# Routed experts on tokens sorted by expert, instead of every expert on every token

## The chip, the core and the metric

One core of a Trainium2 chip runs the whole decoder layer in one launch. The metric is the time of the device in microseconds (us). The kernel before takes 927.76 us, the median of three runs (923.64 to 933.13).

## The reference

Three blocks, each on a layer norm and with a residual: self-attention (4 x 256 tokens of width 256), cross-attention with 16 heads on 1601 context rows of width 64, and a mixture of experts. Only the last is changed:

```python
logits = x @ gate_w.T                       # x: 1024 x 256, 16 experts
scores = softmax(logits)
topk_w, topk_idx = top_k(scores, 2)
combine = sum(one_hot(topk_idx, 16) * topk_w[..., None], axis=1)
gu = einsum('th,ehj->etj', x, w_gate_up)    # 16 x 1024 x 352
h = silu(gu[..., :176]) * gu[..., 176:]
y = einsum('eti,eih,te->th', h, w_down, combine)
gs = x @ shared_gate_up                     # 1024 x 704
y = y + (silu(gs[:, :352]) * gs[:, 352:]) @ shared_down
```

Each token needs two experts of 16. The reference computes all 16 and multiplies 14 of them by zero.

## The kernel before

Every engine's program is written out by hand, with semaphores between the engines. `ps` is PSUM, eight banks of 512 fp32 columns; `big` and `arr` are large SBUF tensors that are cut into named parts and used again in later stages; `arr` is of type fp32r, `big` of fp32.

The first 640 us are attention. Its main loop runs over 16 groups (`G`), each with 13 tiles of keys (`scores`, L450 and L459; `context`, L471). For each group SyncE moves four single rows, of 2 KB in all four together, from `mrow` to `mneg` (L393). TensorE waits for them on `s_mq` in the first tile of the group, before the matmul on L459. `max_rows` on VectorE (L1240, L1241) makes `mrow` of the next group a few us before that group begins. All DMAs are issued by SyncE, on one queue, in the order of the program; between the groups' rows that queue also has the next context (L381) and, once, the tables `rank` and `gate` (L352).

The last part begins with the output projection (L702), the layer norm, the transposes of the tokens (L713) and their split into a high and a low fp32r half (`xhi`, `xlo`), as well as the router (L724, L788 and the chain of small VectorE operations L1444 to L1471). The feed-forward then treats the shared expert and the 16 routed experts as one hidden layer, cut into 25 chunks of 128 hidden units: 3 shared ones (`NS`) and 22 routed ones (`NE`). Each chunk runs in two halves of 512 tokens. For a half, `gate_up` does 12 matmuls of 512 columns (L734), `combine_rows` one matmul that spreads the router's weights over the hidden units (L746, routed chunks only), and `down` 12 matmuls of 256 columns (L758), each as three products of high and low halves. ScalarE applies SiLU (L1007) and makes the high halves (L1021, and L994 for the weights), VectorE multiplies (L1399, L1407) and makes the low halves (L1419), GpSimd makes the weights' low half (L1159). Chunks 4 to 23 are a hardware loop (`Fori`). The results stay in banks 0 to 3 to the end. `down` of half n runs behind `gate_up` of half n + 1, so the vector work of a half lies beside TensorE's next one. At the end VectorE adds the residual (L1495), and four DMAs write the output (L413).

## Time and profile before

| | us |
|---|---|
| median of three runs | 927.76 |
| profiled execution, its own time | 924.38 |
| its span, first to last instruction | 922.6 |
| TensorE busy | 893.3 (97%) |
| VectorE busy | 521.0 (56%) |
| ScalarE busy | 485.9 (53%) |
| GpSimd busy | 322.3 (35%) |

In the profile PE is TensorE's matmuls and PEld its weight loads, which lie beside them; DVE is VectorE, ACT ScalarE, POOL GpSimd, SP SyncE, and SPq is SyncE's queue of DMAs. A matmul on fp32 operands stands in the trace as two records, one on fp32r operands and a transpose as one. Busy shares are averages over stages; what a stage is worth is read from the stretch it fills.

### The profile page before, as it was taken

The page shows a single profiled execution, that of the slowest core. Times are in us where ns is not written, and L with a number is a line of the kernel's source. Part 1 is how long each engine was busy: PE and PEld are TensorE (multiplying, and loading weights), DVE is VectorE, ACT ScalarE, POOL GpSimd, SP SyncE. Part 2 cuts the span into 40 slices and gives each one's busy share as a digit, 9 for nine tenths or more (in the row PEclk, how much of TensorE's full clock was granted, in tenths as well). Part 3 has the DMA queues.
Part 4 walks back from the last instruction along what each step waited for, and adds up shares of the span by engine and source line. Part 5 has one row for each costly group of instructions (what it writes and reads, how often), then busy time and mean ns, then how long its engine had stood idle before and what let it go on. Part 6 is the DMA issues. An engine that isn't in the chain of part 4 may idle for free.

```text
span 922.6 us, 13496 instructions
## 1 busy us (share of the span) xinstructions
PE 893.3 (97%) x4816; PEld 546.0 (59%) x4816; DVE 521.0 (56%) x1047; ACT 485.9 (53%) x646; POOL 322.3 (35%) x163
## 2 busy tenths in 40 slices
PE   6999999999999999999999999999999999999997
PEld 3676544454554554554455445444877778777776
DVE  3455446766666776676676666556454444444444
ACT  3335565667666676666667666665143333333332
POOL 0500037632557533476343353346012121121210
PEclk9999799999999999999999999999999999999999
DMA  9220000000000000000000000000111111111111
GB/s 291 97 92 1 1 20 5 1 1 1 20 1 1 1 1 1 20 1 1 1 1 1 1 2 1 1 1 1 40 40 57 44 40 60 40 52 47 40 40 45
DMA packets 8884, 25.74 MB, mean 28 GB/s; under 512 B 1440, under 2 KB 1952, under 8 KB 8736
## 3 DMA queue, kind: packets, MB, share of 16 engines
q1 hardware_dynamic: 8832, 25.06, 8.2%
q8 instruction: 31, 0.51, 0.2%
q14 instruction: 21, 0.17, 0.1%
HBM read 23.87 MB, written 1.05 MB: 27 GB/s over the span
## 4 chain that ended last, share of the span: by engine, by line
PE 89%; DVE 4%; issue 3%; ACT 2%; DMA 1%; SPq 0%; DVEq 0%; ACTq 0%
PE ps L471 20%; PE ps L734 15%; PE ps L450 15%; PE ps L510 10%; PE ps L758 8%; PE ps L484 4%; PE ps L702 3%; DVE big L1233 2%; PE ps L746 2%; PE ps L615 2%; PE ps L428 2%; PE ps L524 2%; ACT big L864 1%; PE ps L569 1%; PE ps L624 1%
## 5 line engine op out<-in xcount | busy, mean ns | idle before, releaser
L864 ACT ACTIVATE big<-ps 128x1024 f32<-128x1024 f32 (+1 forms) x208 | 212.0, 1023 | 98.6 <-PE ps L450 83.6
L471 PE MATMUL ps<-big,kvn 128*64 128x512 f32 (+1 forms) x832 | 203.0, 606 | 0.0
L1134 POOL TENSOR_TENSOR big<-big 128x1024 f32<-128x1024 f32 x64 | 157.5, 2461 | 101.6 <-ACT big L864 101.4
L450 PE MATMUL ps<-arr 64*128 64x512 f32 (+1 forms) x1248 | 170.4, 398 | 0.9 <-ACT Bo_sb L957 0.9
L1256 DVE TENSOR_TENSOR big<-big 128x1024 f32<-128x1024 f32 (+1 forms) x80 | 115.7, 1447 | 60.9 <-ACT big L864 60.8
L877 ACT ACTIVATE big<-ps 128x836 f32<-128x836 f32 x128 | 110.8, 866 | 71.3 <-PE ps L510 70.6
L510 PEld LDWEIGHTS ps<-arr 64*128 64x128 f32 x512 | 67.2, 186 | 137.2 <-issue 49.9
L510 PE MATMUL ps<-arr 64*128 64x418 f32 x512 | 135.9, 436 | 11.4 <-DVE mxs L1233 7.5
L734 PE MATMUL ps<-arr 128*128 128x512 f32 x600 | 146.1, 392 | 0.3 <-issue 0.2
L450 PEld LDWEIGHTS ps<-arr 64*128 64x128 f32 (+1 forms) x1248 | 111.3, 181 | 32.4 <-issue 6.5
L1233 DVE CUSTOM_DVE_ANT_0 big<-ps,big,mxs 128x418 f32<-128x418 f32 x128 | 78.4, 650 | 80.5 <-PE ps L510 80.5
L734 PEld LDWEIGHTS ps<-arr 128*128 128x128 f32 x600 | 109.5, 188 | 21.6 <-issue 0.4
L1159 POOL TENSOR_TENSOR arr<-big,arr 128x768 fp32r<-128x768 f32 x25 | 46.0, 1841 | 203.1 <-ACT arr L994 203.1
L471 PEld LDWEIGHTS ps<-big,kvn 128*64 128x64 f32 (+1 forms) x832 | 49.8, 136 | 82.1 <-issue 62.6
L1233 DVE CUSTOM_DVE_ANT_0 big<-ps,big 128x418 f32<-128x418 f32 x128 | 70.5, 588 | 49.2 <-PE ps L510 49.2
L1131 POOL TENSOR_TENSOR big<-big 128x1024 f32<-128x1024 f32 x16 | 38.3, 2392 | 147.9 <-ACT big L864 127.5
L758 PE MATMUL ps<-arr 128*128 128x256 f32 x600 | 84.1, 289 | 1.7 <-DVE arr L1419 1.0
L1021 ACT ACTIVATE arr<-big 128x512 fp32r<-128x512 f32 x46 | 29.1, 632 | 105.4 <-DVE big L1407 102.1
L758 PEld LDWEIGHTS ps<-arr 128*128 128x128 f32 x600 | 74.4, 189 | 13.3 <-issue 11.9
L1399 DVE TENSOR_TENSOR big<-big,ps 128x512 f32<-128x512 f32 x46 | 31.6, 687 | 85.7 <-PE ps L734 85.7
L1419 DVE TENSOR_TENSOR arr<-big,arr 128x512 fp32r<-128x512 f32 x46 | 31.9, 693 | 32.2 <-ACT arr L1021 31.4
L1007 ACT ACTIVATE big<-ps 128x512 f32<-128x512 f32 x46 | 27.6, 600 | 38.6 <-PE ps L734 38.6
(146 smaller groups left out, 817.3 us busy)
## 6 DMA issues: line engine op xcount, KB each, us to landing
big<-in_ffw SPq DMA_DIRECT2D x25, 448.0 KB, 3.2
big<-in_wq SPq DMA_DIRECT2D x4, 512.0 KB, 14.5
big<-in_wo SPq DMA_DIRECT2D x4, 512.0 KB, 5.6
kraw<-in_ctxk SPq DMA_DIRECT2D x4, 416.0 KB, 3.3
big<-in_wkcq SPq DMA_DIRECT2D x4, 384.0 KB, 13.7
x_sb<-in_x SPq DMA_DIRECT2D x2, 512.0 KB, 7.3
arr<-mrow SPq DMA_DIRECT2D x64, 2.0 KB
out<-x_sb SPq DMA_DIRECT2D x4, 256.0 KB, 2.2
```

The source lines that it names most:

```text
L450: last = mm(ps[0:m, bank + half, :], w[rows, b % 2, at], q[rows, g % 3, :], start=kt < 2 and w is dhi and q is qhi, stop=kt >= 2 and q is ...
L471: last = mm(ps[64 * r:64 * r + 64, 4, :], kvn[0:m, (g // UNITS) % 2, kt, 0, :], probs[0:m, n % 4, r * 512:r * 512 + 512], start=kt == 0, s ...
L510: last = mm(ps[:, max_bank(r) + half, 0:CW], qhi[rows, g % 3, t * P:(t + 1) * P], keys[rows, b % 2, at], start=True, stop=True)
L734: last = mm(ps[:, bank, :], w[:, slot, at:at + P], a[:, k, tok], start=m == 0, stop=m == len(terms) - 1)
L758: last = mm(o, a[:, parity, t * P:(t + 1) * P], w[:, slot, at:at + D], start=first and m == 0 and tile % 2 == 0, stop=final and m == 2, sk ...
L864: acts(probs[0:m, n % 4, :].rearrange("p (h q) -> p h q", h=2), ps[0:m, bank:bank + 2, :], ACT.Exp).then_inc(s_exp, 1)
L877: acts(above[beside(r)][:, :, :], ps[:, max_bank(r):max_bank(r) + 2, 0:CW], ACT.Relu).then_inc(s_above, 1)
L1131: nc.gpsimd.tensor_tensor(accP, probs[:, (n - 2) % 4, :], probs[:, n % 4, :], ALU.add).then_inc(s_addP, 1)
L1134: nc.gpsimd.tensor_tensor(accP, accP, probs[:, n % 4, :], ALU.add).then_inc(s_addP, 1)
L1159: nc.gpsimd.tensor_tensor(wlo[:, slot, 0:FW - P], wring[:, slot, 0:FW - P], whi[:, slot, 0:FW - P].bitcast(f32), ALU.subtract).then_inc(s_ ...
L1233: V.tensor_tensor_reduce(out=a, in0=ps[:, max_bank(r) + half, 0:CW], in1=a, scale=1.0, scalar=before, op0=ALU.add, op1=ALU.max, accum_out= ...
L1256: V.tensor_tensor(a[0:m], a[0:m], probs[0:m, n % 4, :], ALU.add).then_inc(s_addD, 1)
```

## The change

The shared expert stays as it was, as 3 chunks. The 22 routed chunks, their `combine_rows`, and the loop around them are gone. In their place:

- The tokens are sorted by expert. The router's result becomes, for each token and each of its two choices, a slot in a list in which each expert's tokens begin at a multiple of 128. Nine matmuls of triangular or constant ones count (L880 to L883 of the changed kernel), a chain on VectorE adds up and places. The list has 31 tiles of 128 slots (the most that 2048 entries in 16 groups can need), and all 31 are always worked through.
- `xs` and `ys` are tensors in DRAM of 31 x 128 rows of 1 KB. `xs` is filled with zeros (one DMA of 3968 rows) on SyncE's queue, before the rows `mneg` of the second group. GpSimd then writes the tokens to their slots with 16 indirect DMAs of 128 rows.
- For each tile i: SyncE loads 128 rows of `xs`; TensorE transposes them (2), multiplies by the gate and up weights of the tile's expert (2 matmuls of 352 columns), transposes the hidden rows (2) and multiplies by the down weights (2 matmuls of 256 columns). These matmuls are on fp32 operands. The expert's number comes from `owner` in SBUF into a register, from which the weights' address is made. ScalarE copies the transposed tokens, applies SiLU and copies the result; VectorE multiplies and copies the transposed hidden rows; SyncE stores 128 rows to `ys`. Three tiles are in flight.
- When all rows are stored, GpSimd fetches each token's two rows with 16 indirect DMAs, and VectorE adds them with the router's weights to the residual.
- The weights of all 16 experts (each 128 x 1216 fp32, 608 KB) now lie in SBUF, so there are 16 loads of them: 5 before the rows of groups 2 to 6 (counted from 0, so the second group is 1), 8 after the attention, 3 after the output projection. The three shared chunks and the router's tables are loaded during the attention, too. To make room, some scratch moved to other tensors.

```diff
+IK = I // 2
+EW = 2 * KD * I + 2 * D
+CHOICES = 2
+TILES = (CHOICES * T + E * (P - 1)) // P
+STEPS = T // P
+RING = 4
+LATE = TT * E + 2 * P + E * E + STEPS + TILES
...
+        wraw = (Af[:, 0:FW], Af[:, FW:2 * FW], kf[:, 0:FW])
...
+        WAT = 4608
+        W = part(WAT, WAT + E * EW, a=E)
+        xg = part(0, RING * D, a=RING)
+        yo = part(1024, 1024 + RING * D, a=RING)
+        xT = big[:, 2048:2560].rearrange("p (s k n) -> p s k n", s=2, k=KD)
+        gated = part(2560, 2560 + 2 * I, a=2)
+        hid = part(2912, 2912 + 2 * I, a=2)
+        hidT = big[0:IK, 3264:3776].rearrange("p (s k n) -> p s k n", s=2, k=2)
+        yg = part(WAT, WAT + CHOICES * TT * D, a=CHOICES * TT)
+        xs = nc.dram_tensor("xs", (TILES * P, D), f32).ap()
+        ys = nc.dram_tensor("ys", (TILES * P, D), f32).ap()
...
                 if n == 1:
-                    load("rank", rank[:, :, :], consts[:, P:2 * P].rearrange("p (t e) -> p t e", t=TT))
-                    load("gate", gate_sb[:, :], gate)
+                    sp.wait_ge(s_zero, 1)
+                    sp.dma_start(xs.rearrange("(i p) d -> p i d", p=P),
+                                 zeros.rearrange("p (o d) -> p o d", o=1).broadcast_to([P, TILES, D])).then_inc(s_zeroed, 16)
+                if 2 <= n < 7:
+                    load_expert(9 + n)
+                if n == G - 4:
+                    sp.wait_ge(s_kraw, B)
+                    load("late", lc, lateconsts)
+                    load("gate", gate_sb, gate)
+                    sp.dma_start(wraw[2], ffw[2]).then_inc(ld_ffw[2], 16)
+                if n == G - 1:
+                    sp.wait_ge(s_qp, G)
+                    for c in range(2):
+                        sp.dma_start(wraw[c], ffw[c]).then_inc(ld_ffw[c], 16)
...
+            sp.wait_ge(s_sum, G)
+            sp.wait_ge(s_zeroed, 16)
+            sp.wait_ge(s_mrd, 2 * ROUNDS * G)
+            for e in range(3, 11):
+                load_expert(e)
+            sp.wait_ge(s_o2, 4)
+            for e in range(3):
+                load_expert(e)
+            def load_tokens(i):
+                if i >= RING:
+                    sp.wait_ge(s_xt, i - RING + 1)
+                sp.dma_start(xg[:, i % RING, :], xs[i * P:(i + 1) * P, :]).then_inc(ld_xg[i % RING], 16)
+            def store_rows(i):
+                sp.wait_ge(s_yc, i + 1)
+                sp.dma_start(ys[i * P:(i + 1) * P, :], yo[:, i % RING, :]).then_inc(st_y[i % RING], 16)
+            sp.wait_ge(s_xs, 16 * CHOICES * TT)
+            for i in range(RING):
+                load_tokens(i)
+            for i in range(TILES):
+                if i + RING < TILES:
+                    load_tokens(i + RING)
+                store_rows(i)
...
+            arrived(pe, "late")
+            pe.wait_ge(s_taken, 1)
+            pe.wait_ge(s_hu, 3)
+            both = rt[:, 5].rearrange("p t e -> p (t e)")
+            mm(ps[:, 5, 0:TT * E], above_diag, both, start=True, stop=False, skip_group_check=True)
+            for t in range(1, TT):
+                mm(ps[:, 5, t * E:TT * E], ones, both[:, 0:(TT - t) * E], start=False, stop=t == TT - 1, skip_group_check=True)
+            mm(ps[:, 5, TT * E:2 * TT * E], ones, both, start=False, stop=True, skip_group_check=True).then_inc(s_count, 1)
             pe.wait_ge(s_whi, 3)
             pe.wait_ge(s_wlo, 3)
-            gate_up(4, 0, 0)
+            pe.wait_ge(s_silu, 4)
+            product(0, 2, 0, 4)
+            pe.wait_ge(s_hu, 4)
+            pe.wait_ge(s_place, 1)
+            product(1, 2, 0, 5)
             down(3, 1, 1, 1)
-            gate_up(5, 0, 1)
-            pe.wait_ge(s_silu, 4)
-            pe.wait_ge(s_hu, 4)
-            pe.wait_ge(s_comb, 1)
-            for half in range(2):
-                for t in range(4):
-                    last = nc.tensor.transpose(ps[0:CROWS, 6 + half, t * P:(t + 1) * P], comb[:, 4 * half + t, :].bitcast(f32),
+            gate_up(5, 2, 1)
+            down(4, 2, 0, 0)
+            down(5, 2, 1, 1)
...
+            def tokens_up(i):
+                pe.wait_ge(ld_xg[i % RING], 16 * (i // RING + 1))
+                if i < 2:
+                    pe.wait_ge(s_x3, 2)
+                else:
+                    pe.wait_ge(s_xc, i - 1)
+                for k in range(KD):
+                    last = nc.tensor.transpose(ps[:, i % 2, k * P:(k + 1) * P], xg[:, i % RING, k * P:(k + 1) * P], ident[:, :])
+                last.then_inc(s_xt, 1)
+            def hidden_up(i):
+                pe.wait_ge(s_h, i + 1)
+                if i < 2:
+                    pe.wait_ge(s_silu, NH)
+                    pe.wait_ge(s_hu, NH)
+                else:
+                    pe.wait_ge(s_htc, i - 1)
+                for k in range(2):
+                    last = nc.tensor.transpose(ps[0:IK, 4 + i % 2, k * P:(k + 1) * P], hid[:, i % 2, k * IK:(k + 1) * IK],
                                                ident[:, :])
-                last.then_inc(s_ct, 1)
-            down(4, 0, 0, 0)
-            pe.wait_ge(s_ctc, 2)
-            half_chunks(3, 1, first=True)
-            with pe.Fori(0, PAIRS) as i:
-                for slot in range(2):
-                    half_chunks(i * 2 + 4 + slot, slot)
-            half_chunks(NF - 1, 0)
-            down(NH - 1, 0, 1, 1, final=True)
+                last.then_inc(s_ht, 1)
+            def expert_gate_up(i, expert):
+                if i == 0:
+                    pe.wait_ge(ld_w, 16 * E)
+                pe.wait_ge(s_xc, i + 1)
+                if i < 2:
+                    pe.wait_ge(s_x3, 4)
+                else:
+                    pe.wait_ge(s_h, i - 1)
+                for k in range(KD):
+                    w = W[:, bass.ds(expert, 1), k * 2 * I:(k + 1) * 2 * I].rearrange("p o n -> p (o n)")
+                    last = mm(ps[:, 2 + i % 2, 0:2 * I], xT[:, i % 2, k, :], w, start=k == 0, stop=k == KD - 1)
+                last.then_inc(s_gu, 1)
+            def expert_down(i, expert):
+                pe.wait_ge(s_htc, i + 1)
+                if i >= 2:
+                    pe.wait_ge(s_yc, i - 1)
+                for k in range(2):
+                    w = W[0:IK, bass.ds(expert, 1), KD * 2 * I + k * D:KD * 2 * I + (k + 1) * D]
+                    last = mm(ps[:, 6 + i % 2, 0:D], hidT[:, i % 2, k, :], w.rearrange("p o n -> p (o n)"), start=k == 0, stop=k == 1)
+                last.then_inc(s_yd, 1)
+            pe.wait_ge(s_owner, 1)
+            of_tile = {}
+            for i in range(TILES + 2):
+                if i < TILES:
+                    of_tile[i] = pe.value_load(owner[0:1, i:i + 1], min_val=0, max_val=E - 1)
+                    tokens_up(i)
+                if i >= 2:
+                    hidden_up(i - 2)
+                if 1 <= i <= TILES:
+                    expert_gate_up(i - 1, of_tile[i - 1])
+                if i >= 2:
+                    expert_down(i - 2, of_tile[i - 2])
...
+            def tokens_copied(i):
+                act.wait_ge(s_xt, i + 1)
+                if i >= 2:
+                    act.wait_ge(s_gu, i - 1)
+                acts(xT[:, i % 2, :, :], ps[:, i % 2, 0:KD * P].rearrange("p (k n) -> p k n", k=KD), ACT.Copy).then_inc(s_xc, 1)
+            def expert_silu(i):
+                act.wait_ge(s_gu, i + 1)
+                if i >= 2:
+                    act.wait_ge(s_h, i - 1)
+                acts(gated[:, i % 2, :], ps[:, 2 + i % 2, 0:I], ACT.Silu).then_inc(s_sg, 1)
+            def rows_copied(i):
+                act.wait_ge(s_yd, i + 1)
+                if i >= RING:
+                    act.wait_ge(st_y[i % RING], 16 * (i // RING))
+                acts(yo[:, i % RING, :], ps[:, 6 + i % 2, 0:D], ACT.Copy).then_inc(s_yc, 1)
+            for i in range(TILES + 2):
+                if i < TILES:
+                    tokens_copied(i)
+                if 1 <= i <= TILES:
+                    expert_silu(i - 1)
+                if i >= 2:
+                    rows_copied(i - 2)
...
-            nc.gpsimd.memset(ones64, 1.0).then_inc(s_const, 1)
+            nc.gpsimd.memset(zeros, 0.0).then_inc(s_zero, 1)
...
+            def at_slot(c, t):
+                return bass.IndirectOffsetOnAxis(ap=idx[:, c * TT + t:c * TT + t + 1], axis=0)
+            pool.wait_ge(s_zeroed, 16)
+            pool.wait_ge(s_slot, 1)
+            for t in range(TT):
+                for c in range(CHOICES):
+                    pool.indirect_dma_start(xs, at_slot(c, t), xn[:, t // 4, t % 4, :], None).then_inc(s_xs, 16)
+            for i in range(RING):
+                pool.wait_ge(st_y[i], 16 * len(range(i, TILES, RING)))
+            for t in range(TT):
+                for c in range(CHOICES):
+                    pool.indirect_dma_start(yg[:, c * TT + t, :], None, ys, at_slot(c, t)).then_inc(ld_yg[t], 16)
...
+            dve.wait_ge(s_count, 1)
+            link(V.reduce_sum(members, ps[:, 5, TT * E:2 * TT * E].rearrange("p (t e) -> p e t", t=TT), AX.X))
+            link(V.tensor_tensor(full, over(members, 2, [P, E, STEPS]), over(steps, 1, [P, E, STEPS]), ALU.is_gt))
+            link(V.reduce_sum(parts, full, AX.X))
+            link(V.tensor_tensor(table[:, :, :], earlier, over(parts, 1, [P, E, E]), ALU.mult))
+            link(V.reduce_sum(base, table[:, :, :], AX.X))
+            V.tensor_tensor(place[:, :, :], ps[:, 5, 0:TT * E].rearrange("p (t e) -> p t e", t=TT), over(base, 1, [P, TT, E]),
+                            ALU.add).then_inc(s_place, 1)
+            dve.wait_ge(s_place, 1)
+            for c in range(CHOICES):
+                link(V.tensor_tensor(placed[:, :, :], taken[:, c], place[:, :, :], ALU.mult))
+                link(V.reduce_sum(slots[:, c, :], placed[:, :, :], AX.X))
+            V.tensor_copy(idx[:, :], slots[:, :, :].rearrange("p c t -> p (c t)")).then_inc(s_slot, 1)
+            link(V.scalar_tensor_tensor(out=through, in0=base, scalar=1.0 / P, in1=parts, op0=ALU.mult, op1=ALU.add))
+            link(V.tensor_tensor(passed, over(through[0:1], 1, [1, TILES, E]), over(tiles[0:1], 2, [1, TILES, E]), ALU.is_le))
+            link(V.reduce_sum(ranked, passed, AX.X))
+            V.tensor_scalar(owner[:, :], ranked, float(E - 1), None, ALU.min).then_inc(s_owner, 1)
...
+            def expert_times_up(i):
+                dve.wait_ge(s_sg, i + 1)
+                if i >= 2:
+                    dve.wait_ge(s_ht, i - 1)
+                V.tensor_tensor(hid[:, i % 2, :], gated[:, i % 2, :], ps[:, 2 + i % 2, I:2 * I], ALU.mult).then_inc(s_h, 1)
+            def hidden_copied(i):
+                dve.wait_ge(s_ht, i + 1)
+                if i >= 2:
+                    dve.wait_ge(s_yd, i - 1)
+                V.tensor_copy(hidT[:, i % 2, :, :], ps[0:IK, 4 + i % 2, 0:2 * P].rearrange("p (k n) -> p k n", k=2)).then_inc(s_htc, 1)
+            for i in range(TILES + 2):
+                if i >= 2:
+                    hidden_copied(i - 2)
+                if 1 <= i <= TILES:
+                    expert_times_up(i - 1)
+            for t in range(TT):
+                dve.wait_ge(ld_yg[t], 16 * CHOICES)
+                for c in range(CHOICES):
+                    ins = V.scalar_tensor_tensor(out=x_sb[:, t, :], in0=yg[:, c * TT + t, :], scalar=rs[:, 3 + c, t:t + 1],
+                                                 in1=x_sb[:, t, :], op0=ALU.mult, op1=ALU.add)
+                    if c == 0:
+                        link(ins)
+                ins.then_inc(s_fin, 1)
```

On SyncE, around the rows of the first groups, there stands before:

```order
L393 DMA arr<-mrow 1x4x128 x3
L381 DMA kraw<-in_ctxk 128x832 [waits s_kraw]
L352 DMA big<-in_consts 128x128 [waits s_sc,s_mrow]
L352 DMA big<-in_gate 128x32
L393 DMA arr<-mrow 1x4x128 x4
L393 DMA arr<-mrow 1x4x128 [waits s_sc,s_mrow]
L393 DMA arr<-mrow 1x4x128 x3
```

and in the changed kernel:

```order
L463 DMA arr<-mrow 1x4x128 x3
L439 DMA kraw<-in_ctxk 128x832 [waits s_kraw]
L447 DMA xs<-big 128x31x256 [waits s_zero,s_sc,s_mrow]
L463 DMA arr<-mrow 1x4x128 x4
L433 DMA big<-in_experts 128x1216 [waits s_sc,s_mrow]
L463 DMA arr<-mrow 1x4x128 x4
```

The zero fill of `xs` stands where two small tables stood, in front of the second group's rows; an expert's weights stand in front of the third group's.

On TensorE, from the third `down` on (`down` of half 2), there stands before:

```order
L758 MATMUL ps<-arr 128x256 x12
L734 MATMUL ps<-arr 128x512 x12
L758 MATMUL ps<-arr 128x256 x12
L734 MATMUL ps<-arr 128x512 x12
L822 MATMUL ps<-ident,arr 48x128 x8
L758 MATMUL ps<-arr 128x256 x12
L734 MATMUL ps<-arr 128x512 x12
L746 MATMUL ps<-arr 128x512
L758 MATMUL ps<-arr 128x256 x12
```

and in the changed kernel, with the counts first and the last products of the shared expert behind them:

```order
L832 MATMUL ps<-arr 128x256 x12
L880 MATMUL ps<-dkv,kcos 128x128
L882 MATMUL ps<-dkv,kcos 128x112
...
L882 MATMUL ps<-dkv,kcos 128x16
L883 MATMUL ps<-dkv,kcos 128x128
L815 MATMUL ps<-arr 128x512 x12
L832 MATMUL ps<-arr 128x256 x12
L815 MATMUL ps<-arr 128x512 x12
L832 MATMUL ps<-arr 128x256 x24
L946 TENSOR_LOAD owner
```

The counts wait for the router's choices, and the remaining shared work stands behind them.

One tile of the routed experts on TensorE, 29 times between the first and the last two:

```order
L946 TENSOR_LOAD owner
L946 ISA x2
L904 MATMUL ps<-ident,big 128x128 x2
L916 MATMUL ps<-ident,big 88x128 x2
L930 ISA
L930 MATMUL ps<-big 128x352
L930 ISA
L930 MATMUL ps<-big 128x352
L939 ISA
L939 MATMUL ps<-big 128x256
L939 ISA
L939 MATMUL ps<-big 128x256
```

L904 is of tile i, L930 of tile i - 1, L916 and L939 of tile i - 2; TENSOR_LOAD fetches the expert's number, ISA sets registers.

## Rows read from the trace of the kernel before

**Rows 1.** The page: engines' busy time, and shares of the chain that ended last.

```profile
PE 893.3 (97%) x4816; PEld 546.0 (59%) x4816; DVE 521.0 (56%) x1047; ACT 485.9 (53%) x646; POOL 322.3 (35%) x163
...
PE 89%; DVE 4%; issue 3%; ACT 2%; DMA 1%; SPq 0%; DVEq 0%; ACTq 0%
```

**Rows 2.** Busy time by stretch: us, then each engine, PEclk, DMA share, GB/s.

```profile
core 0: us, PE busy (x) PEld busy (x) DVE busy (x) ACT busy (x) POOL busy (x), PEclk, DMA share, GB/s
0.00:643.00 643.00, 620.29 (x3396) 328.88 (x3396) 395.02 (x829) 391.04 (x502) 274.62 (x137) 0.99 0.06 20
...
705.00:916.00 211.00, 210.99 (x1100) 166.30 (x1100) 90.34 (x131) 72.87 (x109) 38.71 (x21) 1.00 0.13 42
```

**Rows 3.** Chain of waits, 705 to 716 us: start, us, what.

```profile
707.84 0.43 PE ps L746
708.26 1.62 PE ps L758 x12
709.88 2.75 PE ps L734 x12
```

**Rows 4.** Chain of waits, from 640 us on.

```profile
643.38 7.10 PE ps L702 x32
...
665.50 0.87 PE ps L713 x8
...
697.99 1.66 PE ps L758 x12
```

**Rows 5.** Timeline of SyncE's queue and TensorE, 146 to 156 us: start, us, instruction.

```profile
147.82 0.33 SPq L352 DMA_DIRECT2D big<-in_consts  x1
...
148.68 2.43 SPq L393 DMA_DIRECT2D arr<-mrow  x4
...
153.81 0.40 PE L459 MATMUL ps<-arr 64*128 64x512 f32 x2
```

**Rows 6.** Timeline of SyncE's queue, then TensorE's L459, 170 to 200 us.

```profile
181.21 2.42 SPq L393 DMA_DIRECT2D arr<-mrow  x4
...
L459 PE MATMUL ps<-arr x4: 390/391/394, 188.3 to 189.2; 64*128 64x512 f32 x4
```

**Rows 7.** DMAs by line: times, KB each, median us from issue to landing.

```profile
big<-in_ffw SPq DMA_DIRECT2D x25, 448.0 KB, 3.2
...
out<-x_sb SPq DMA_DIRECT2D x4, 256.0 KB, 2.2
...
big<-in_consts SPq DMA_DIRECT2D x1, 64.0 KB, 1.8
bqk_sb<-in_bqk SPq DMA_DIRECT2D x1, 2.0 KB, 8.3
```

**Rows 8.** Busy time and DMA rate (last column) in the first 23 us.

```profile
0.00:23.00 23.00, 13.98 (x44) 8.60 (x45) 7.99 (x34) 7.77 (x15) 1.55 (x9) 1.00 0.91 291
```

**Rows 9.** Groups of instructions from 650 us on: busy, mean ns, idle before.

```profile
L1399 DVE TENSOR_TENSOR big<-big,ps 128x512 f32<-128x512 f32 x46 | 31.6, 687 | 85.7 <-PE ps L734 85.7
...
L1007 ACT ACTIVATE big<-ps 128x512 f32<-128x512 f32 x46 | 27.6, 600 | 38.6 <-PE ps L734 38.6
...
L1139 POOL TENSOR_TENSOR big<-big 128x512 f32<-128x512 f32 x1 | 1.3, 1269 | 10.9 <-DVE big L1267 10.9
```

**Rows 10.** Timeline of VectorE, 694 to 700 us.

```profile
696.04 0.29 DVE L1462 TENSOR_TENSOR big<-big 128x128 f32<-128x128 f32 x1
```

**Rows 11.** Busy time and granted clock (third column from the end) by stretch.

```profile
105.00:106.00 1.00, 1.00 (x10) 0.99 (x10) 0.13 (x1) 0.84 (x2) 0.00 (x0) 0.96 0.00 0
106.00:119.00 13.00, 11.49 (x41) 5.91 (x40) 6.86 (x22) 5.06 (x8) 0.00 (x0) 0.50 0.00 1
...
922.00:923.00 1.00, 0.00 (x0) 0.00 (x0) 0.00 (x0) 0.00 (x0) 0.00 (x0) 0.50 0.00 0
```

**Rows 12.** Chain of waits at the very end.

```profile
916.99 1.68 PE ps L758 x12
...
918.70 0.69 DVE x_sb L1495
```

More of the change, by code:

```diff
@@ new lines, in build @@
+        ones = lc[:, 256:384]
+        earlier = lc[:, 384:640].rearrange("p (e f) -> p e f", e=E)
+        steps = lc[:, 640:640 + STEPS]
+        tiles = lc[:, 640 + STEPS:640 + STEPS + TILES]
+        gate_sb = cf[:, 704:704 + KD * E]
+        rs = cf[:, 736:784].rearrange("p (a t) -> p a t", a=6)
+        members = cf[:, 784:800]
+        parts = cf[:, 800:816]
+        base = cf[:, 816:832]
+        through = cf[:, 832:848]
+        slots = cf[:, 848:864].rearrange("p (c t) -> p c t", c=CHOICES)
@@ L1535 @@
     A = np.asarray
-    cos, sin, sel, consts = _tables()
+    cos, sin, consts, late = _tables()
     gu = A(L0_ffn_w_gate_up)
```

292 lines of the change are left out of this document (126 added, 166 removed).

## The prediction

> **What bounds the kernel now.** The page first: TensorE is busy for 97% of the span and makes 89% of the chain that ended last [rows 1]. By stretches, the attention holds 643 us with TensorE busy for 620, and from 705 to 916 us it is busy for 210.99 of 211 us at full clock [rows 2]. That second stretch is the routed experts; the chain there repeats three pieces, L746 0.43, L758 1.62 and L734 2.75 us, 4.79 us from one half-chunk to the next [rows 3]. 44 half-chunks make 210.8 us, all of it TensorE's, with nothing waited for. In the attention TensorE also waits for SyncE's queue: the second group's four rows are issued from 148.68 us for 2.43 us, and the matmul that needs them, L459, starts at 153.81 [rows 5]. The whole forecast is read from three things: what replaces the 4.79 us, what stands in front of the four rows, and what the new passages through DRAM cost where TensorE has nothing else to do.
>
> **Removed.** 44 x 4.79 = 210.8 us on TensorE, the whole path. The vector work removed with it lay beside it (L1399 idle 85.7 us waiting for TensorE [rows 9]) and gives nothing of its own.
>
> **TensorE's new work.** The price of fp32 operands comes from L702: 16 matmuls of 256 columns, 32 records, take 7.10 us [rows 4], so 1.73 ns per column, where L734's fp32r takes 2.75 us for 12 x 512, or 0.45 ns. A tile has 2 x 352 + 2 x 256 = 1216 columns, 2.11 us, and four transposes at 0.87 / 8 = 0.11 us [rows 4], 0.44 us: 2.55 us. Half-chunks become tiles, and 31 x 2.55 = 79 us stand against 210.8.
>
> What a tile takes beyond that: the hidden rows' transpose waits for SiLU and the product behind `gate_up`. L1007 takes 600 ns and L1399 687 for 512 columns [rows 9]; 176 columns are less, say 0.35 and 0.35, with gaps some 0.9 us, and TensorE has 0.88 us of `down` and 0.22 of transposes to do meanwhile. That is just covered. The load ring is four deep, and a load of two tiles ahead has some 5 us for its 128 KB, which by the 64 KB in 1.8 us and the 256 KB in 2.2 [rows 7] take about 2. Not covered by any row is TENSOR_LOAD with the register moves in front of each tile. Below: nothing, since the array still works on the `down` ahead of it. Above: a read's 1.8 us for every tile. I take 0.45, near the lower end, because TensorE's loop, which also moves registers, shows no idle at all [rows 2]. **A tile is 3.0 us**, bounds 2.55 and 4.35. The Trainium skill, in "DMA: Bandwidth & Descriptors", under latency and other measured facts, puts a floor of about 600 ns under such a load; with that all exposed a tile would be 3.15 us and the sum 5 us more. No row here shows it.
>
> **The way into the tiles.** The router's choices are ready when L1462 ends, at 696.3 us [rows 10]. The counts are nine fp32 matmuls with 704 columns, 1.2 us; eleven small VectorE operations at 0.32 us (0.29 and a gap [rows 10]), 3.6 us; with hand-overs the slots stand at **702 us**. Then GpSimd issues 16 indirect DMAs. No row shows one. Below: SyncE's issue, 2.42 / 4 = 0.6 us [rows 6]. Above: each waits for its own landing, 0.6 + 2.2 = 2.8 us with the 2.2 us of the output's stores [rows 7]. I take **1.4 us**, by the nearest row of GpSimd's own, a pass over 512 columns in 1.27 us [rows 9]: 22.4 us, and 2.2 until the last lands, 726.6. SyncE's first load of a tile, 0.5 + 1.8 us: **728.9**. The rest of the shared expert, 5.5 us of `gate_up` and 4.9 of `down` (three at 1.62 [rows 3]) plus the waits between them, ends at about 712 and lies beside this; so TensorE stands still for about 17 us, which the 4.79 us pieces never let it do.
>
> **The tiles and the way out.** 31 x 3.0 = 93, and 4 for filling and draining three stages: 825.9. Copy, issue and store of the last tile 0.4 + 0.4 + 2.2: 828.9. Sixteen gathers at 1.4 and a landing: 853.5. The last addition 0.7 (L1495 [rows 12]), issue and store of the output 0.7 + 2.2: **857.1**, where before the span ends at 922.6. The weights' 11 late loads, 11 x 0.62 = 6.8 MB at 291 GB/s [rows 8], take 24 us from about 651 and are in by 682, long before use.
>
> **The zero fill.** It writes 4.06 MB (31 x 128 rows of 1 KB) on SyncE's queue, and the second group's rows are behind it. At 291 GB/s [rows 8] that is 14 us. Does a small transfer wait for the large one ahead of it? `bqk`, 2 KB, issued at the start behind six loads (L352 and L355), landed only after 8.3 us, while 64 KB alone take 1.8 [rows 7]. So the four rows land at about 147.8 + 0.4 + 14 + 2.4 + 1.8 = 166.4 if their issue is held back, 164.0 if not, and TensorE wants them at 153.8: 10 to 13 us of standstill in a stretch where it has no slack. **12 us** with some half-clock time behind it. Bounds 0 (the DMA engines take the rows beside it) and 25 (half the rate, for pieces of 1 KB). The five experts' loads before groups 2 to 6, 608 KB each, by the 448 KB in 3.2 us [rows 7] about 3.8 us, delay rows that are issued 7.1 us before their use (181.21 and 188.3 [rows 6]) and need some 2.4 + 1.8: nothing. What covers them is this slack of 3 us; if it is gone, each costs a us or two. The same goes for the 0.8 MB in front of groups 12 and 15 (counted from 0). The scratch moved elsewhere costs nothing.
>
> After a standstill the clock is low: 0.50 in the last us of the span, with TensorE idle since 918.7 [rows 11, 12]. The first tiles then run at 1.2 GHz; 2 us.
>
> **Sum.** 857.1 + 12 + 2 = 871 us of span, and with the 1.8 us between span and time, **873 us**, 5.6% under the profiled 924.38. That execution lies 0.4% under the median of the runs, 927.76.
>
> **Rivals.**
>
> *The clock does not hold in the tiles; slower than before.* From 106 to 119 us the granted clock was 0.50, although TensorE was counted busy for 11.49 of 13 us, with short waits between small matmuls and transposes [rows 11]. So waits of a fraction of a us can be enough, and a tile has four hand-overs and many transposes. At 1.2 GHz the 2.55 us are 5.1, with the 0.45 us 5.55: 31 x 2.55 = 79 us more, 952 us. It decides from about 4.6 us a tile on, where 31 x 1.6 eats the 50 us of gain; register loads of 1.8 us with anything else exposed would come to the same place. For it: that stretch. Against it: fp32 columns stream for 2.1 of 3 us, and the attention's loop, with its waits, keeps 0.99 [rows 2]. 13%. The Trainium skill, "TensorE: Matmul & The Clock Gate", has it under a second HAM failure mode: short idle times between groups of matmuls that change banks let the clock swing between its levels. By that rule, the trace agrees around 106 us and disagrees in the attention.
>
> *The indirect DMAs run one after another*, 2.8 us each: 32 x 1.4 = 45 us more, 918 us, no change. For it: the program leaves only 2048 bytes of scratch for such DMAs (`dynamic_dma_scratch_size`). Against it: nothing in the program waits between them. 15%.
>
> *The zero fill stalls nothing*: 14 us less, 859 us. For it: small transfers may pass beside large ones; against it, `bqk`. 12%.
>
> That the change does not do what it says is no case: all 31 tiles run whatever the routing, so the work on TensorE is fixed by the program.
>
> **Chances.** Forecast, with tile and DMA prices inside 2.7 to 3.4 and 0.9 to 2.0 us: 55%, 848 to 900. The rivals as given, 13, 15 and 12%; the remaining 5% is a pile-up beyond 940. Range: 848 (both prices at their low ends, 9 and 16 us less) to 940, which takes in the serial DMAs and leaves out the half clock and that rest. About 1% is what a measurement of this kernel can tell from no change, here 9 us. Faster takes the forecast, the cheap fill and 3 of the 15: 70%. Same takes 10 of the 15. Slower takes the clock, the pile-up and the last 2: 20%.
>
> **What would show it.** In the changed trace: TensorE idle before the second group's L540, ending with the rows' landing (10 to 13 us); a PE gap of some 17 us from about 724 us on; GpSimd's queue with 16 DMAs at 1.4 us, twice; tiles 3.0 us apart, with PEclk 1.00 after the first ones; nothing idle at groups 2 to 6. Tiles over 4.6 us, or DMAs over 2.9, make the forecast wrong.

## The result

The changed kernel takes 852.86 us, median of 4 runs (851.39 to 861.53), against 926.57 us (923.64 to 933.13, 4 runs) of the kernel before on the same chip: 0.9215 of its time, 95% interval 0.9135 to 0.9295. The forecast was 873 us, with a range of 848 to 940. Its direction and its mechanism hold. It is 20 us too high, and most of that is one term.

### The profile page after: what moved, and what is told of

It reads as the page before. It is cut to its first block, busy times and chain, and to the rows that moved or that the text cites. A ratio compares the mean times of both kernels' runs of the same rounds, so it can differ in the third digit from the quotient of the medians.

```text
span 849.2 us, 11676 instructions
## 1 busy us (share of the span) xinstructions
PE 767.5 (90%) x4098; PEld 442.3 (52%) x4098; DVE 464.3 (55%) x1004; ACT 441.4 (52%) x627; POOL 313.0 (37%) x174
## 4 chain that ended last, share of the span: by engine, by line
PE 80%; issue 5%; DVE 5%; POOL 3%; DMA 2%; ACT 2%; SPq 1%; POOLq 0%; ACTq 0%; DVEq 0%
PE ps L552 21%; PE ps L531 16%; PE ps L591 11%; PE ps L930 5%; PE ps L565 4%; PE ps L783 3%; PE ps L939 3%; DVE big L1370 3%; PE ps L696 2%; PE ps L509 2%; POOL xs L1299 2%; PE ps L605 2%; POOL big L1304 2%; PE ps L650 1%; ACT big L985 1%
## 5 line engine op out<-in xcount | busy, mean ns | idle before, releaser
L531 PE MATMUL ps<-arr 64*128 64x512 f32 (+1 forms) x1248 | 172.4, 402 | 0.9 <-ACT Bo_sb L1078 0.9
L531 PEld LDWEIGHTS ps<-arr 64*128 64x128 f32 (+1 forms) x1248 | 112.9, 183 | 32.6 <-issue 6.5
L1304 POOL DMA_INDIRECT big<-ys,idx x16 | 15.2, 950 | 92.6 <-DMA ys<-big 88.1
L930 PE MATMUL ps<-big 128*128 x124 | 43.3, 473 | 0.0
L1634 DVE TENSOR_TENSOR big<-big,ps 128x176 f32<-128x176 f32 x31 | 10.5, 338 | 54.9 <-ACT big L1179 54.9
L565 PE MATMUL ps<-hT,A_sb 128*128 128x256 f32 x128 | 35.7, 403 | 0.0
L939 PE MATMUL ps<-big 88*128 x124 | 32.0, 379 | 0.6 <-DVE big L1640 0.6
L904 PE MATMUL ps<-ident,big 128*128 128x128 f32 x62 | 12.7, 288 | 18.4 <-DMA big<-xs 18.3
L1267 POOL TENSOR_TENSOR big<-xn 128x512 f32<-128x512 f32 x16 | 21.5, 1347 | 19.1 <-DVE xn L1404 19.1
L783 PE MATMUL ps<-Bo_sb,big 128*128 128x256 f32 x128 | 28.3, 381 | 0.0
## 6 DMA issues: line engine op xcount, KB each, us to landing
xs<-big SPq DMA_DIRECT2D x1, 3968.0 KB, 14.5
```

Of the source, the lines that this page charges most:

```text
L531: last = mm(ps[0:m, bank + half, :], w[rows, b % 2, at], q[rows, g % 3, :], start=kt < 2 and w is dhi and q is qhi, stop=kt >= 2 and q is ...
L565: last = mm(ps[:, 5, t * S:(t + 1) * S], A_sb[:, k, u * 256 + t * P:u * 256 + (t + 1) * P], hT[:, k, b * S:(b + 1) * S], start=k == 0, sto ...
L783: last = mm(ps[:, i, t2 * D:(t2 + 1) * D], ctxn[:, UNITS * i + u, t * S + t2 * P:t * S + (t2 + 1) * P], Bo_sb[:, p8, :], start=p8 == 0, st ...
L930: last = mm(ps[:, 2 + i % 2, 0:2 * I], xT[:, i % 2, k, :], w, start=k == 0, stop=k == KD - 1)
L939: last = mm(ps[:, 6 + i % 2, 0:D], hidT[:, i % 2, k, :], w.rearrange("p o n -> p (o n)"), start=k == 0, stop=k == 1)
```

## The profile after

The profiled execution took 851.39 us, with a span of 849.2 us (before: 924.38 and 922.6). The page's busy times and shares of the chain, which answer to [rows 1]:

```profile
PE 767.5 (90%) x4098; PEld 442.3 (52%) x4098; DVE 464.3 (55%) x1004; ACT 441.4 (52%) x627; POOL 313.0 (37%) x174
...
PE 80%; issue 5%; DVE 5%; POOL 3%; DMA 2%; ACT 2%; SPq 1%; POOLq 0%; ACTq 0%; DVEq 0%
```

TensorE lost 126 us of work, but the span only 73: 52 us of the work taken away came back as time in which TensorE stands still. The chain says for whom: GpSimd and the DMAs have 5% of it where the DMAs had 1% and GpSimd nothing.

The next view is busy time by stretch, with the columns of [rows 2]; the third from the end is the granted clock, as a share of full speed. The cuts are the end of the attention (654), the slots (712), the first tile (739 to 745), the last tile (820) and the end.

```profile
0.00:654.00 654.00, 624.50 (x3397) 330.87 (x3398) 395.24 (x829) 391.28 (x503) 275.15 (x138) 0.98 0.10 33
...
712.00:739.00 27.00, 8.08 (x52) 7.08 (x50) 7.20 (x15) 1.86 (x3) 15.93 (x16) 0.71 0.25 87
739.00:745.00 6.00, 5.31 (x15) 2.90 (x16) 0.76 (x2) 1.47 (x4) 0.00 (x0) 0.60 0.25 74
745.00:820.00 75.00, 74.40 (x357) 56.45 (x356) 22.76 (x60) 28.82 (x88) 0.00 (x0) 1.00 0.32 97
820.00:849.00 29.00, 0.80 (x4) 0.37 (x2) 7.75 (x16) 0.38 (x1) 15.21 (x16) 0.54 0.39 118
```

Three stretches differ from the kernel before. The attention holds 11 us more than the 643 of [rows 2]. In front of the tiles and behind them TensorE is idle for 19 and 28 us, while GpSimd issues 16 DMAs each time. And from 745 to 820 us it is busy for 74.40 of 75 us at full clock.

TensorE's waits (line, who ended the wait: sum, times, longest) name the two long gaps:

```profile
PE ps L904 <- DMA big<-xs: 18.3, 1, 18.3
...
PE ps L540 <- DMA arr<-mrow: 7.7, 1, 7.7
```

L904 is the first transpose of the first tile, L540 the second group's matmul that needs its four rows.

**The wait behind the zero fill**, in the chain of waits (start, us, what) around 150 us:

```profile
147.77 7.26 SPq L463
...
157.73 3.40 DMA arr<-mrow
...
161.18 0.80 PE ps L540 x2
```

The rows' first issue is held in SyncE's queue for 7.26 us; the four take 11.23 us together, where they took 2.43 [rows 5]. L540 starts at 161.18 instead of 153.81 and then runs at half clock (0.80 us for two where `before` has 0.40). Together the attention ends 10.5 us later, at 653.8 (the start of the output projection, L783) against 643.38 [rows 4].

**The way into the tiles**, in the chain; the step before the first row here is the fourteenth scatter:

```profile
731.38 2.11 issue
733.50 0.97 POOL xs L1299
...
734.77 2.40 DMA xs<-xn,idx
...
737.19 2.02 DMA big<-xs
...
739.25 0.69 PE ps L904 x2
...
740.68 2.62 PE ps L930 x4
```

A scatter is 0.96 us on GpSimd and 0.30 until the next, with one gap of 2.11 us in front of the fifteenth. The first tile runs at half clock: L930 takes 2.62 us.

**A tile**, later in the same chain:

```profile
752.01 1.19 PE ps L930 x4
753.20 0.86 PE ps L939 x4
754.06 0.22 PE ps L904 x2
754.28 0.22 PE ps L916 x2
754.50 1.19 PE ps L930 x4
```

From L930 to L930 it is 2.49 us: `gate_up`, `down`, and two pairs of transposes. There is no piece between them, so nothing is waited for, the TENSOR_LOAD included. This stands where 4.79 us for a half-chunk stood [rows 3].

**The way out**: 16 gathers, the first at 823.80, then

```profile
841.38 0.94 POOL big L1304
...
842.63 3.02 DMA big<-ys,idx
...
845.68 0.49 DVE x_sb L1651
```

## The experiments

Twelve kernels ran. All times of runs are medians, and each ratio is to the kernel before, timed beside it, with its 95% interval. Since a median of one kernel moves by about 1%, the stages of the traces decide wherever an effect is small. The stages are: attention end; from there to the slots (L1615's start); to the first L904; the tiles, from there to the start of the last matmul of L939; to the first gather (L1304); to the end. "Attention end" is the start of the output projection.

```
                   attn end  slots  1st tile  tiles  gather   end    span
after                653.8    58.6    26.8     81.2    3.4   25.4   849.2
fill late            652.8    59.5    26.7     81.6    3.4   25.3   849.3
fill on ScalarE      646.0    58.5    26.9     81.2    3.3   25.4   841.3
constant expert      655.1    58.6    26.9     80.8    3.4   25.2   850.0
scratch 4096         654.9    58.5    25.2     81.8    3.4   25.4   849.2
half the scatters    661.1    58.5    15.1     81.4    3.4   25.2   844.7
half sums            654.6    58.5    27.0     66.0    3.4   25.2   834.7
 and constant        653.8    58.5    27.0     61.3    3.4   25.4   829.4
kept busy            659.5    58.6    26.7     81.0    3.3   25.2   854.3
counts early         653.8    57.4    29.0     81.0    3.4   25.3   849.9
three edits          644.6    56.1    25.3     81.5    3.4   25.3   836.2
24 tiles             656.5    58.6    27.0     63.7    3.3   25.5   834.6
before               643.3                                       922.6
before + fill        654.0                                       933.2
```

The first column also carries a disturbance that has nothing to do with the edits. A stretch of half clock near the start, 13 us long in `before` [rows 11], starts before 100 us and lasts until about 125 in some executions. The kernel with the late fill is one; these rows answer to [rows 11]:

```profile
106.00:119.00 13.00, 13.00 (x51) 8.71 (x50) 4.87 (x14) 6.29 (x10) 0.00 (x0) 0.50 0.01 1
...
119.00:125.00 6.00, 5.25 (x20) 2.38 (x21) 2.84 (x9) 1.74 (x3) 0.00 (x0) 0.50 0.00 0
```

It was long in the traces with the late fill, half the scatters, kept busy and 24 tiles, and adds 5 to 8 us to their attention, by comparison with the traces that have the same code there and the short stretch.

### The zero fill: where it stands in the queue

Late: the fill is issued behind the second group's rows instead of ahead of them.

```
-                if n == 1:
-                    sp.wait_ge(s_zero, 1)
-                    sp.dma_start(xs..., zeros...).then_inc(s_zeroed, 16)
                 ... the group's loads and its four rows ...
+                if n == 1:
+                    (the same three lines)
```

> The zero fill of xs is issued behind the second group's four rows instead of in front of them; nothing else. My theory (the rows queue behind the 4.06 MB on the same queue): the 7.66 us of idle before L540 go, and so do the us at half clock behind it; attention ends about 10.5 us earlier and the time falls from 852.9 to about 842. Rival (the fill takes bandwidth, wherever it stands, or the rows of the third group or other loads are hit instead): an idle time of several us turns up elsewhere in TensorE's attention, and less than 3 us are gained.

845.37 us, 0.9118 (0.9079 to 0.9156), 7.5 us under the changed kernel where about 10.5 were expected. The wait at L540 is not among TensorE's waits at all. Its trace's attention end says little, because its long stretch at half clock hides the gain: the traced execution took 851.12 us at a mean granted clock of 0.948, while the two at 0.960 and 0.963 took 842.38 and 842.94, the expected time. The kernel with three edits below, which places the fill alike, ends the attention at 644.6, 9.2 us earlier than `after`.

On ScalarE's queue: the same fill, issued by ScalarE in the first group. SyncE waits for its end before it issues the third group's loads.

```
+                    if g == 0 and k == 5:
+                        act.wait_ge(s_zero, 1)
+                        nc.scalar.dma_start(xs..., zeros...).then_inc(s_zeroed, 16)
...
+                if n == 2:
+                    sp.wait_ge(s_zeroed, 16)
```

> The zero fill is issued by ScalarE, on its own DMA queue, at the same point of the first group, so that it runs at the same time as the rows but not in front of them. If what held the rows was their place in one queue, they pass: idle before L540 under 3 us, time about 843 to 845. If it was the DMA engines being full for the 14.5 us of the fill, the idle time stays near 7 us and the time near 853.

844.85 us, 0.9124 (0.9099 to 0.915), as expected. The same bytes in as long a time (14.8 us) beside the rows instead of ahead of them in their queue. ScalarE issues the fill at 150.06 us, 0.2 us behind the first row's issue and ahead of the other three, so it lasts until 164.9; the rows have landed at 157.47. Its chain of waits:

```profile
149.87 0.57 SPq L461
...
151.81 5.66 DMA arr<-mrow
...
157.51 0.51 PE ps L538 x2
```

An issue takes 0.57 us again instead of 7.26. The landing takes 5.66 us, beside the fill, and TensorE waits 1.4 us instead of 7.7. So it is the order in one queue that costs, and only a little the bytes. This is how the Trainium skill has it, in "DMA: Bandwidth & Descriptors", section on queues, rings and completion order: a DMA engine goes round between the queue rows that have work for it, packet by packet. The trace agrees: the group's 2 KB pass the 4 MB of the fill when it is in another queue row, and wait for it in their own.

The fill alone, in the kernel before the change:

```
+                    sp.wait_ge(s_zero, 1)
+                    sp.dma_start(xs..., zeros...).then_inc(s_zeroed, 16)
                     load("rank", ...)
```

> The kernel before the change, with one thing added: the 4 MB of zeros written to DRAM on SyncE's queue ahead of the second group's rows, where the changed kernel has it. Its output does not depend on it. Theory (the fill costs what the changed trace shows, 7.7 us of waiting and 3.4 of half clock, in the attention): 926.6 + 11 = 938 us, 934 to 941. Rival (the 10.5 us by which the attention ends later in the changed kernel come from other things in it, such as the larger weights' loads or the moved buffers): less than 930 us.

935.11 us (935.0 to 940.68), 1.0103 (1.0063 to 1.0143). By the trace 10.7 us later at the end of the attention (654.0 for 643.3) and 10.6 in the span; by the medians 7.8, and the time lies in the range expected. Its wait:

```profile
PE ps L468 <- DMA arr<-mrow: 8.1, 1, 8.1
```

So the fill alone costs as much as the whole 10.5 us of the changed kernel, and nothing is left for the larger weights' loads, as forecast.

### A tile: register, sums, number

Constant expert: no register is loaded, so the tiles do not follow the routing.

```
-                    of_tile[i] = pe.value_load(owner[0:1, i:i + 1], min_val=0, max_val=E - 1)
+                    of_tile[i] = i // 2
```

> The expert of tile i is the constant i // 2 instead of a number loaded into a register, so TENSOR_LOAD and the register moves of all 31 tiles are gone; the routing is left out of the tiles' products and the output is another one. My theory now (TensorE's sequencer runs ahead of the array, the tile is 2.49 us of matmuls and transposes alone): tiles stay at 2.49 us and the time at 853, within 2 us. Rival (each load costs the 0.45 us that the prediction gave it, and the arithmetic was otherwise too dear): tiles of about 2.05 us, 14 us less.

852.24 us, 0.9214 (0.9175 to 0.9253); tiles 80.8 us for 81.2, and still 2.49 us from one L930 to the next. The load and the moves of 31 tiles cost some 0.4 us together.

Half sums: each contraction has one of its two halves, so the products are incomplete.

```
-                for k in range(KD):
+                for k in range(1):
-                for k in range(2):
+                for k in range(1):
```

> Each tile's gate, up and down products use only the first half of their sum: one matmul of 352 and one of 256 columns instead of two of each; half of the contraction is left out. TensorE's work per tile falls from 2.49 to about 1.47 us. Theory (TensorE's columns bound the tile, and the chain matmul, SiLU, product, transpose is just covered): tiles of about 1.6 us, set by 0.6 of matmul, 0.76 to the product's end and 0.22 of transpose; 31 x 0.9 = 28 us less, time about 826. Rival (loads and stores of the tiles' rows, or ScalarE, already stand right behind): tiles stay above 2.1 us and less than 12 us are gained.

837.63 us, 0.9065 (0.9018 to 0.9113). The time was expected at 826, with tiles of 1.6 us. The tiles fall to 66.0 us, about 2.05 us each: halving the columns gives 15.2 us of the 31 x 1.02 = 32 that they hold. In the chain a small piece of "issue" appears, which the full kernel doesn't have:

```profile
762.02 0.41 PE ps L904 x2
762.43 0.22 PE ps L916 x2
762.65 0.72 PE ps L930 x2
763.37 0.58 PE ps L939 x2
763.95 0.10 issue
```

Half sums and constant expert together, the two edits above in one kernel:

> The changed kernel with half of both sums over the contraction left out in the tiles, and in addition the expert of a tile taken as a constant in place of the loaded register, so neither routing nor products are whole. With half the sums alone a tile takes 2.05 us where its records hold about 1.6. Theory (what is left is the hand-over through ScalarE and VectorE and the records themselves, not the load of the register): the tile stays at 2.0 to 2.05 us. Rival (the register load and the moves in front of each tile show as soon as the array has less to do): the tile falls to 1.6 to 1.75 us, 10 us over 31 tiles.

831.47 us, one run. The tiles fall to 61.3 us, 1.79 us each in the chain:

```profile
760.52 0.22 PE ps L904 x2
760.74 0.36 PE ps L916 x2
761.10 0.59 PE ps L930 x2
761.70 0.62 PE ps L939 x2
762.32 0.22 PE ps L904 x2
```

Here my theory fell and the rival came near, though neither met it. The register is part of the floor: taking it out gives 4.7 us over the tiles, 0.15 each, and 0.26 in a steady one. The same edit gives 0.4 us in all where the sums are whole. Something else shows as well once the tiles are this short: TensorE stands still twice, 0.8 us in all, for a load of rows from `xs` that took about 3 us. Between 745 and 800 us, L939's weight loads wait for VectorE's copy of the hidden rows (L1640) 29 times, 13.8 us in all, so the hand-over is in the remaining 1.79 us. How much of it that makes is not told apart: the matmuls' ends are modelled, and in this chain L916 is longer than in `after` for the same columns (0.36 us for 0.22), and L939 longer than half (0.62 of 0.86).

24 tiles of slots in place of 31, which these inputs fill but others would not:

```
-TILES = (CHOICES * T + E * (P - 1)) // P
+TILES = 24
```

> The changed kernel with 24 tiles of slots in place of 31: these inputs fill just 24, so the sum is the whole one for them, but it would not be for every routing. Theory (each tile is 2.49 us of TensorE and nothing else is tied to their number but the zero fill): 7 x 2.49 = 17.4 us less, and 1 to 2 us less of waiting behind a fill that is 0.9 MB smaller: 834 us, 831 to 838. Rival (loads and stores of tiles or the gather set the pace in part, and the time does not follow the number): over 842 us.

834.26 us (831.02 to 836.7), 0.8984 (0.8949 to 0.902). The tiles take 63.7 us, 17.5 less for seven fewer: 2.50 us each, so their time goes with their number, at the 2.49 us of the chain. The wait at L540 is 5.0 us for 7.7, behind a fill 0.9 MB smaller.

### The indirect DMAs and the gap in front of the tiles

Scratch of 4096 bytes:

```
-    nc = bacc.Bacc("TRN2", ..., dynamic_dma_scratch_size=2048)
+    nc = bacc.Bacc("TRN2", ..., dynamic_dma_scratch_size=4096)
```

> Only the scratch for software DMAs is 4096 bytes instead of 2048. In the changed kernel GpSimd stands still for 2.11 us before its 15th scatter, and for 0.30 before every other. Theory: the descriptors of 14 DMAs fill the ring, and the 15th waits for room; with twice the ring that gap becomes 0.30 us, and 1.8 us are gained, since the scatters are on the path. Rival: the gap has another cause (a fetch of instructions, the landing of the first DMAs) and stays, with no gain.

850.43 us, 0.9191 (0.9147 to 0.9236), which the runs don't tell from `after`. The traces do. GpSimd's idle time in front of its scatters, for `after`:

```profile
L1299 POOL DMA_INDIRECT xs<-xn,idx x16: 957/961/1265, 713.4 to 734.8; - x16
...
  issue: 6.4, 15
```

and with 4096 bytes:

```profile
L1299 POOL DMA_INDIRECT xs<-xn,idx x16: 956/960/1291, 714.5 to 734.0; - x16
...
  issue: 4.6, 15
```

The gap in front of the fifteenth is gone and the first tile comes 1.6 us earlier. The other gaps stay at 0.30 us and the DMAs at 0.96. The scratch stops GpSimd once in 16, and is not what sets the rate of the others.

Half the scatters: those of the second choice are left out, so half the tokens' slots stay zero; SyncE waits for eight instead of 16.

```
-                for c in range(CHOICES):
+                for c in range(1):
```

> Only the tokens' first choice is scattered, 8 indirect DMAs instead of 16; the second choice's rows of xs stay zero, so half of the routed work is left out of the output while every tile is still worked through. Theory (each scatter is 1.27 us on the path, TensorE idle meanwhile): 8 x 1.27 and the 1.8 us of the long gap less, 12 us, time about 841, TensorE's idle time before the first tile down from 18.3 to about 6 us. Rival (the scatters overlap with each other's landing or with the owner's chain): under 6 us.

840.02 us, 0.9058 (0.9015 to 0.9101). From slots to tile 15.1 us for 26.8: 11.7 less, of which 8 x 1.26 are 10.1 and the gap of 2.11, now absent, saves 1.8. So nothing else holds the first tile back, and each of the eight is worth its full 1.26 us.

Kept busy: 38 matmuls whose result nothing reads fill TensorE's gap.

```
             down(5, 2, 1, 1)
+            for _ in range(38):
+                mm(ps[:, 7, 0:D], ident[:, :], Bo_sb[:, 0, :], start=True, stop=True)
```

> 38 fp32 matmuls of 256 columns into an unused bank stand behind the last down of the shared expert, 16.9 us of work in TensorE's 18.3 us of idle time before the first tile; nothing waits for their result. Theory (the clock falls while TensorE stands still, and the first tiles run at 1.2 GHz until it rises): PEclk stays 1.00, the first tile's L930 takes 1.2 us instead of 2.6, and about 2.4 us are gained. Rival (the clock falls anyway, or the matmuls run over and push the first tile back): no change or some us slower.

856.89 us, 0.9242 (0.9191 to 0.9294): no gain where 2.4 us were expected. The matmuls end 1.79 us before the first tile at 744.84, and the clock falls all the same, only later (granted clock in the third column from the end):

```profile
743.00:745.00 2.00, 0.21 (x2) 0.16 (x2) 0.00 (x0) 0.00 (x0) 0.00 (x0) 1.00 0.50 149
745.00:746.00 1.00, 0.67 (x5) 0.33 (x4) 0.00 (x0) 0.38 (x1) 0.00 (x0) 0.96 0.76 227
746.00:749.00 3.00, 3.00 (x7) 1.55 (x6) 0.00 (x0) 0.70 (x2) 0.00 (x0) 0.50 0.15 44
```

The tiles take 81.0 us for 81.2. The clock's share of this term, 2 us in the forecast, wasn't to be had this way; whether matmuls right up to the first tile would hold it wasn't tried.

Counts early: the matmuls that count the slots, and VectorE's additions for them, go ahead of the rest of the shared expert.

```
-            down(1, 0, 1, 1, first=True)
-            ...
             arrived(pe, "late")
             ... the counts ...
+            down(1, 0, 1, 1, first=True)
+            ...
```

> On VectorE the operations of the shared expert that stood between the router's steps are moved behind the slots (all but one product), and TensorE counts right after the third up product instead of after the third down. Theory (the chain router, counts, slots, scatter is the path; TensorE has 18 us to spare): the slots are ready some 2.7 us earlier, and so is the end. Rival (the shared expert's hidden parts come so late that TensorE finishes it after the tokens' rows have landed): TensorE's idle time before the first tile vanishes and nothing is gained.

855.35 us, 0.9226 (0.9182 to 0.927): no gain where 2.7 us were expected. The slots come 1.2 us earlier, but the gap in front of the fifteenth scatter grows to 4.17 us, and the first tile comes 1.0 us later after all:

```profile
730.20 4.17 issue
734.37 0.96 POOL xs L1299
```

A new wait of 3.1 us at L875 takes most of what the order gave. Why the gap grew is open; in the next kernel, with the counts early and 4096 bytes, there is none.

### All three

The late fill, 4096 bytes, and the counts early with one product of the shared expert kept ahead of them to cover that wait:

> The changed kernel with three edits at once: the zero fill is issued behind the second group's rows, the scratch for GpSimd's transfers holds 4096 bytes, and the additions that the router's counts need come before the two silus and additions that nothing here waits for. Nothing is left out. Theory (the stages lie on one path behind each other, so their gains add): 852.9 less 7.5 to 9.5 for the fill's place, less 1.6 for the gap in front of the 15th scatter, less 1 to 2 for the counts: about 841 us, 838 to 845. Rival (what one stage gives, the next waits for): no better than the fill's place alone, 845.

837.85 us (835.39 to 844.11, 6 runs), 0.9044 (0.901 to 0.9079), an interval that lies wholly below the changed kernel's. That is better than the 841 (838 to 845) expected. By stages: 9.2 us in the attention, 2.5 to the slots, 1.5 to the first tile, tiles unchanged within 0.3: 13.0 of span, all accounted for. Nothing is left out of it. GpSimd's gaps in it:

```profile
L1299 POOL DMA_INDIRECT xs<-xn,idx x16: 959/962/1347, 701.7 to 721.5; - x16
...
  issue: 4.6, 15
```

## Why the prediction was right, and where it was 20 us high

Against the predicted terms, in spans (871 and 849.2):

```
                              predicted    measured
slots ready, fill aside         702          701.9   (712.4 less 10.5)
from there to the first scatter   -            1.0
scatters and last landing       24.6         23.7
first load of a tile             2.3          2.1
tiles, with the clock's 2       99           81.6
last copy, store, first gather   3.0          3.0
gathers and last landing        24.6         21.9
last addition and output         3.6          3.5
zero fill                       12           10.5
```

The tiles are counted here to the end of the last L939, as in the forecast; hence 81.6 where the table of stages has 81.2.

**The mechanism** is shown. The 210.8 us of half-chunks went, 31 short tiles came. GpSimd's two rows of DMAs stand on the path on either side, because TensorE has nothing else left. The slots were ready when predicted; the 1.0 us from them to the first scatter was in no term.

**The mis-sized term is the tile**: "A tile is 3.0 us". It is 2.49 us, which over 31 tiles is 15.8 of the 21.8 us. The array's own work was put at 2.55 and is 1.19 + 0.86 + 0.44 = 2.49. The rest is the 0.45 us given to TENSOR_LOAD. It costs nothing there: the constant expert shows 0.4 us over all tiles. The lower bound, "since the array still works on the `down` ahead of it", was the right value, and the runs fit its reason: with the work halved the load does show, at 0.15 to 0.26 us. The trace of before already had a loop with register moves and no idle time [rows 2], which spoke for the bound itself; it held no load from SBUF, so it could not decide.

The Trainium skill's floor of about 600 ns for such a load ("DMA: Bandwidth & Descriptors", latency and other measured facts) is neither confirmed nor refuted by that: exposed in full it would have given 3.1 us a tile, and the trace has 2.49. Even with half the sums no more than 0.26 us of it can be seen.

Filling, draining and the half clock of the first tile were put at 6 us together and are 81.6 - 31 x 2.49 = 4.4.

**The indirect DMAs** were put at 1.4 us and are 1.27 for the scatters (1.42 with the one long gap) and 1.25 for the gathers. GpSimd's nearest row [rows 9] has 1.27, but for a pass over 512 columns, another kind of work: that it comes so close is luck, and no run ties the two. The last landings are 2.40 and 3.02 us, counted from the start of the issue, so only 15 issues of each row lie ahead of them; the forecast had 16 and 2.2 us behind them. Together 3.6 us less than forecast.

**The zero fill** was put at 12 us and is 10.5, by the kernel with the fill alone 10.7. The working was right in kind, that a small transfer waits behind a large one in its queue. The 14.5 us landing is the 14 us of the sum. What I had added for the rows themselves, 2.4 us of issue and 1.8 of landing, was not to be added: they land at 161.13 and the fill at 147.34 + 14.5 = 161.8, so they come in with its end. The wait is therefore 7.7 us and not the 10 to 13 of the forecast. What brings it back to 10.5 is the half clock after it, 2.8 us (the granted clock is 0.50 from 161 to 165 us), for which the forecast had no figure of its own; so the total came nearer than its working.

**The rivals.** *The clock does not hold in the tiles*: refuted, with 74.40 of 75 us busy at 1.00. What the Trainium skill describes under a second HAM failure mode ("TensorE: Matmul & The Clock Gate") does not show in this loop, although it changes banks four times in 2.49 us: there is hardly any idle time between its groups to begin with. With half sums there is some, 3.5 us in 58 (745 to 803 us) in pieces of about 0.1, and the clock held 1.00 there too. *The indirect DMAs run one after another*: refuted, since issues are 1.26 us apart while one takes 2.4 from its start to land. The scratch that spoke for it stops GpSimd once. *The zero fill stalls nothing*: refuted by the wait at L540, and twice more by moving it. Nothing is idle at groups 2 to 6: the wait of 7.7 us is the only one of L540 for its rows, and the next group's L540 follows L531 without a gap at 197.42 us.

## What to carry to other kernels

When a long block on the bound engine becomes short, price what stands in front of it and behind it before the block itself: here 26.8 us in and 25.4 us out, set mostly by 32 DMAs at about 1.26 us on GpSimd, now weigh as much as 21 tiles. A cost at the front of a loop whose engine still has work queued belongs at its lower bound unless a row shows it bare. A large transfer without a deadline goes behind the small ones that have one, or into another queue; its place alone cost 1% here (1.0103).

## What the runs showed of the chip

- An indirect DMA of 128 rows of 1 KB keeps GpSimd 0.96 us, with 0.30 until the next, whichever way it goes. It lands 2.4 us (scatter) or 2.8 (gather, the median) after the start of its issue.
- With 2048 bytes of scratch GpSimd stops once, in front of the fifteenth: 2.11 us, in one kernel 4.17. With 4096 it doesn't.
- The granted clock was 0.96 for 1 us and then 0.50 for 3 although TensorE had stood still for only 1.79 us before and worked at full clock for 17 us ahead of that; it fell while TensorE was already at work again.
- The stretch of half clock in the attention lasts about 13 us in some traces and some 30 in others, with the same code ahead of it (`before` and four of the traces of the changed kernel's variants). It moves the span by 5 to 8 us. That it is also most of the 1% by which runs of one kernel differ is likely and not shown: the longer runs have the lower mean clock (the changed kernel: 861.53 us at 0.940, 851.39 at 0.956), but none of this kernel's longer runs was traced.
